# Interleaved rows for the stacked queries and keys, and a later slot for the second normalising and its router work

## The edit

It has three parts. First, the scratch layout is reordered so that the two heads of a pair stand in alternating rows 0 to 95: a store covers all 128 partitions (6 instead of 12 stores for q and for k in each period), a load of queries covers both heads (6 instead of 8 loads for each half), the loads of keys go to every second row, the score matmul contracts 96 rows, and the tiles of the queries are no longer set to zero first. Second, the second normalising on POOL moves from slot 12, ahead of the split of the second half of the values in slot 13, to slot 14 behind it. Third, the transposes of its result move from slots 14 and 15 to slots 12 and 13 of the next period, the router product from slot 12 to slot 15 of that period, the store of the normalised rows to slot 3 of the next period, and the router softmax to slots 2 to 4 one period later. `released` and `number` follow the order of `JOBS`.

```diff
--- before.py
+++ after.py
@@ -142,6 +142,10 @@
 VP = 3 * DH + 1
 NU = G * U
 LT, LE, LP, LO = 2, 3, 4, 5
+
+ROWS = 2 * 3 * DH
+STORES = DC * 3
+LOADS = DC * 3
 
 
 def attention(nc, c, a, x2_dram, xln_dram, q_dram, k_dram):
@@ -222,15 +226,17 @@
         x2_v = x2_dram.rearrange("(g b) p d -> g p b d", b=GB)
         xln_v = xln_dram.rearrange("(g b) p d -> g p b d", b=GB)
 
-        write_v = {n: dram.rearrange("g c e n d j t -> g c n e (d j) t") for n, dram in (("q", q_dram), ("k", k_dram))}
-        read_v = {n: dram.rearrange("g c e n d j t -> g c e (n d) j t") for n, dram in (("q", q_dram), ("k", k_dram))}
+
+        write_v = {n: dram.rearrange("g c d n e j t -> g c n d (e j) t") for n, dram in (("q", q_dram), ("k", k_dram))}
+        read_q = q_dram.rearrange("g c d n e j t -> g c (d n e) j t")
+        read_k = k_dram.rearrange("g c d n e j t -> g c e (d n) j t")
 
         STACK = {"q": (0, 1, 0), "k": (0, 0, 1)}
 
 
         JOBS = ((0, "xnT", 0, 0), (1, "xnT", 0, 1), (2, "k", 0, 0), (3, "k", 0, 1), (4, "q", 0, 0), (5, "q", 0, 1),
                 (6, "oT", -2, 0), (7, "oT", -2, 1), (8, "v", 0, 0), (9, "wo", -2, 0), (10, "wo", -2, 1), (11, "v", 0, 1),
-                (12, "lg", -3, 0), (14, "xlnT", -2, 0), (15, "xlnT", -2, 1))
+                (12, "xlnT", -3, 0), (13, "xlnT", -3, 1), (15, "lg", -3, 0))
         jobs = [(r, s, kind, r + of, i) for r in range(G + 3) for s, kind, of, i in JOBS if 0 <= r + of < G]
         number = {(kind, g, i): j for j, (r, s, kind, g, i) in enumerate(jobs)}
         jobs_at = {}
@@ -253,7 +259,7 @@
             return [v3[:, g % 2, 2 * i:2 * i + 2, :, n * DH:(n + 1) * DH].rearrange("p b h d -> p (b h) d") for n in range(3)]
 
         def slots(step):
-            for r in range(-1, G + 3):
+            for r in range(-1, G + 4):
                 for s in range(U):
                     step(r, s, U * (r - 1) + s)
 
@@ -271,16 +277,15 @@
             sp.dma_start(bo[:], a["bo"].partition_broadcast(P)).then_inc(const_loaded, 16)
 
             def spread_half(g, half):
-                sp.wait_ge(q_stored, 192 * (g + 1))
-                sp.wait_ge(k_stored, 192 * (g + 1))
+                sp.wait_ge(q_stored, 16 * STORES * (g + 1))
+                sp.wait_ge(k_stored, 16 * STORES * (g + 1))
                 if g:
                     sp.wait_ge(score_full, (g - 1) * U + (half + 1) * U // 2)
                 t = slice(half * 2 * S, (half + 1) * 2 * S)
                 for ch in range(DC):
+                    sp.dma_start(raw(qs[half][0:ROWS, ch]), read_q[g % 2, ch][:, :, t]).then_inc(spread[half], 16)
                     for e in range(2):
-                        rows = slice(e * 64, e * 64 + 3 * DH)
-                        sp.dma_start(raw(qs[half][rows, ch]), read_v["q"][g % 2, ch, e][:, :, t]).then_inc(spread[half], 16)
-                        sp.dma_start(raw(kb[half][rows, ch, :, e, :]), read_v["k"][g % 2, ch, e][:, :, t]).then_inc(spread[half], 16)
+                        sp.dma_start(raw(kb[half][e:ROWS:2, ch, :, e, :]), read_k[g % 2, ch, e][:, :, t]).then_inc(spread[half], 16)
 
             def step(r, s, n):
                 if s == 0:
@@ -306,19 +311,18 @@
                         i = s - at
                         if r >= 2:
                             for half in range(2):
-                                sp.wait_ge(spread[half], 16 * 8 * (r - 1))
+                                sp.wait_ge(spread[half], 16 * LOADS * (r - 1))
                         sp.wait_ge(split, r * 2 + i + 1)
                         for n, x in enumerate(STACK[name]):
-                            for e in range(2):
-                                sp.dma_start(write_v[name][r % 2, i, n, e], raw(tile[e * 64:(e + 1) * 64, i, x])).then_inc(stored, 16)
+                            sp.dma_start(write_v[name][r % 2, i, n], raw(tile[:, i, x])).then_inc(stored, 16)
                 if s == 9 and 0 <= r < G:
                     spread_half(r, 0)
                 if s == 12 and 0 <= r - 2 < G:
                     sp.wait_ge(x2_ready, (r - 1) * 2)
                     sp.dma_start(x2_v[r - 2], x2[:]).then_inc(x2_stored, 16)
-                if s == 14 and 0 <= r - 2 < G:
-                    sp.wait_ge(xln_ready, (r - 1) * GB)
-                    sp.dma_start(xln_v[r - 2], xln[:]).then_inc(xln_stored, 16)
+                if s == 3 and 0 <= r - 3 < G:
+                    sp.wait_ge(xln_ready, (r - 2) * GB)
+                    sp.dma_start(xln_v[r - 3], xln[:]).then_inc(xln_stored, 16)
 
             sp.wait_ge(fixed, 3)
             slots(step)
@@ -328,7 +332,6 @@
         @block.gpsimd
         def _(pool):
             for i in range(2):
-                nc.gpsimd.memset(qs[i][:].bitcast(F32), 0.0)
                 nc.gpsimd.memset(kb[i][:].bitcast(F32), 0.0)
             nc.gpsimd.memset(eps[:], EPS).then_inc(fixed, 1)
             nc.gpsimd.memset(minus_half[:], -0.5).then_inc(fixed, 1)
@@ -372,11 +375,6 @@
                     if r >= 0:
                         pool.wait_ge(xnT_full, (r + 1) * 2)
                     normalise(x_in, xn, 0, r + 1, stats_ready, rstd_link, xn_ready)
-                if s == 12 and 0 <= r - 2 < G:
-                    if r > 2:
-                        pool.wait_ge(xln_stored, (r - 2) * 16)
-                        pool.wait_ge(xlnT_full, (r - 2) * 2)
-                    normalise(x2, xln, 1, r - 2, stats2_ready, rstd2_link, xln_ready)
                 if s in (10, 13) and 0 <= r < G:
                     i = (s - 10) // 3
                     first, second, third = v_parts(r, i)
@@ -392,6 +390,11 @@
                     pool.wait_ge(v_link, link + 3)
                     nc.gpsimd.tensor_tensor(third, by_head(vr[:]), second, ALU.subtract).then_inc(v_ready, 1)
                     pool.wait_ge(v_ready, r * 2 + i + 1)
+                if s == 14 and 0 <= r - 2 < G:
+                    if r > 2:
+                        pool.wait_ge(xln_stored, (r - 2) * 16)
+                        pool.wait_ge(xlnT_full, (r - 2) * 2)
+                    normalise(x2, xln, 1, r - 2, stats2_ready, rstd2_link, xln_ready)
 
             slots(step)
 
@@ -406,12 +409,12 @@
                 g, b, m = u // U, u % U // UB, u % UB
                 half, ch, t = b // 2, m // 2, slice((b % 2) * S, (b % 2 + 1) * S)
                 if u % (U // 2) == 0:
-                    pe.wait_ge(spread[half], 16 * 8 * (g + 1))
+                    pe.wait_ge(spread[half], 16 * LOADS * (g + 1))
                 if u >= 2:
                     pe.wait_ge(negs_ready, u - 1)
                 for i in range(2):
                     j = (m % 2) * 2 + i
-                    end = nc.tensor.matmul(score_ps[u % 2][:, 2 * i:2 * i + 2, :], qs[half][:, ch, j, t], kb[half][:, ch, j, :, t],
+                    end = nc.tensor.matmul(score_ps[u % 2][:, 2 * i:2 * i + 2, :], qs[half][0:ROWS, ch, j, t], kb[half][0:ROWS, ch, j, :, t],
                                            start=True, stop=True)
                 end.then_inc(score_full, 1)
 
@@ -531,12 +534,12 @@
                 if kind == "k":
                     act.wait_ge(k_full, g * 2 + i + 1)
                     if g:
-                        act.wait_ge(k_stored, 192 * g)
+                        act.wait_ge(k_stored, 16 * STORES * g)
                     nc.scalar.activation(kx[:, i, 0, :], ps[:], ACT.Identity, bias=bqk[:, 1, i:i + 1]).then_inc(khi_ready, 1)
                 if kind == "q":
                     act.wait_ge(q_full, g * 2 + i + 1)
                     if g:
-                        act.wait_ge(q_stored, 192 * g)
+                        act.wait_ge(q_stored, 16 * STORES * g)
                     nc.scalar.activation(qx[:, i, 0, :], ps[:], ACT.Identity, bias=bqk[:, 0, i:i + 1]).then_inc(qhi_ready, 1)
                 if kind == "oT":
                     act.wait_ge(oT_full, g * 2 + i + 1)
@@ -567,8 +570,8 @@
                     read(*what)
                 if 0 <= n < NU:
                     exps(n)
-                if s == 14 and r - 3 in (3, 7, 11, 15):
-                    act.wait_ge(lgx_ready, (r + 1) // 4)
+                if s == 3 and r - 4 in (3, 7, 11, 15):
+                    act.wait_ge(lgx_ready, r // 4)
                     nc.scalar.activation(lgx[:], lgx[:], ACT.Exp).then_inc(lg_out, 1)
 
             slots(step)
@@ -681,10 +684,10 @@
                     if r >= 0:
                         dve.wait_ge(xn_ready, (r + 1) * GB)
                     norm(x_in, 0, norm_at[0, r + 1], stats_ready)
-                if s == 14 and r - 3 in (3, 7, 11, 15):
-                    softmax((r - 3) // 4)
-                if s == 15 and r - 3 in (3, 7, 11, 15):
-                    softmax_end((r - 3) // 4)
+                if s == 2 and r - 4 in (3, 7, 11, 15):
+                    softmax((r - 4) // 4)
+                if s == 4 and r - 4 in (3, 7, 11, 15):
+                    softmax_end((r - 4) // 4)
 
             slots(step)
 
@@ -1301,8 +1304,8 @@
 def program(nc, a, y_dram):
```

(6 more changed lines are left out.)

## The computation

```python
def _L0_xattn_ref(x, y, mask, Wq, bq, Wk, bk, Wv, bv, Wo, bo):
    q = x @ Wq.T + bq; k = y @ Wk.T + bk; v = y @ Wv.T + bv      # then split into 16 heads of 16
    score = jnp.einsum('bqhd,bkhd->bhqk', q, k) / np.sqrt(HEAD)
    score = score + (1.0 - mask[:, None, :, :]) * -1000000000.0
    attn = jax.nn.softmax(score, axis=-1)
    out = jnp.einsum('bhqk,bkhd->bqhd', attn, v).reshape(B, Sq, D)
    return out @ Wo.T + bo

def _L0_ffn_ref(x, gate_w, w_gate, w_up, w_down):
    affinity = jnp.transpose(jax.nn.softmax(jnp.einsum('bsd,ed->bse', x, gate_w), axis=-1), (0, 2, 1))
    gating, idx = jax.lax.top_k(affinity, k)                     # k = 32
    x_in = x[bidx, idx]
    h = jax.nn.silu(jnp.einsum('bekd,eid->beki', x_in, w_gate)) * jnp.einsum('bekd,eid->beki', x_in, w_up)
    x_e = jnp.einsum('beki,edi->bekd', h, w_down)
    return jnp.zeros_like(x).at[bidx, idx].add(gating[..., None] * x_e)

x = x + jnp.tanh(g_xattn[0]) * _L0_xattn_ref(_layernorm(x), ctx_1024, mask, ...)
x = x + jnp.tanh(g_ffn[0]) * _L0_ffn_ref(_layernorm(x), ...)
```

## Baseline

| what | value |
|---|---|
| median of 3 runs | 2012.51 us (2011.91 to 2014.81) |
| the profiled execution: its time, its span | 2017.43 us, 2015.7 us |
| PE busy | 1776.8 us (88% of the span) |
| DVE busy | 1477.6 us (73%) |
| ACT busy | 1054.9 us (52%) |
| POOL busy | 633.0 us (31%) |
| granted PE clock, mean | 0.936 of full speed |
| store to scratch, q and k (L313) | 192 DMAs each of 128 KB |
| load from scratch, q and k (L282, L283) | 128 DMAs each of 192 KB |

### One profiled run, no edit

How to read it: one execution, slowest core, us unless ns; L and a number is a source line. 1 busy time by engine, 2 the same in 40 slices (tenths; PEclk the granted TensorE clock), 3 DMA queues, 4 the chain that set the end, 5 groups by cost and what they waited for, 6 DMA issues and landing times.

```text
span 2015.7 us, 36730 instructions
## 1 busy us (share of the span) xinstructions
PE 1776.8 (88%) x11912; PEld 1541.8 (76%) x11912; DVE 1477.6 (73%) x4543; ACT 1054.9 (52%) x2216; POOL 633.0 (31%) x775
## 2 busy tenths in 40 slices
PE   2578888888888874499999999999999999999994
PEld 1467777777777763488888888888888888888883
DVE  2588888888888873377776887776878766777654
ACT  1578787778877862334444354443444433444322
POOL 5355566665566542221211122110222201111000
PEclk9789998988998976699999999999999999999996
DMA  4999999999999943443535456353564534555315
GB/s 126 186 200 214 222 221 204 210 217 207 211 231 203 187 102 125 158 136 121 194 116 167 147 190 227 132 159 124 192 221 158 183 115 158 172 165 175 109 49 182
DMA packets 241388, 343.34 MB, mean 170 GB/s; under 512 B 20912, under 2 KB 185904, under 8 KB 239152
## 3 DMA queue, kind: packets, MB, share of 16 engines
q1 hardware_dynamic: 241200, 341.01, 62.8%
HBM read 231.88 MB, written 109.05 MB: 169 GB/s over the span
## 4 chain that ended last, share of the span: by engine, by line
PE 56%; DVE 1%; DMA 1%; SPq 1%; POOL 1%; ACT 0%; issue 0%; DVEq 0%; ACTq 0%
PE e_y L954 6%; PE e_y L953 6%; PE e_y L952 6%; PE e_g L935 6%; PE e_g L936 6%; PE e_g L937 6%; PE e_u L935 6%; PE e_u L937 6%; PE e_u L936 6%; PE e_beside L972 2%; PE e_beside L994 2%; POOL e_xlo L1127 1%; SPq L875 0%; DMA y<-e_cy 0%; PE e_beside L979 0%
## 5 line engine op out<-in xcount | busy, mean ns | idle before, releaser
L1100 ACT ACTIVATE e_hh<-e_g 128x512 f32<-128x512 f32 x256 | 153.1, 598 | 531.8 <-PE e_g L937 531.7
L1277 DVE TENSOR_TENSOR e_hh<-e_u,e_hh 128x512 f32<-128x512 f32 x256 | 176.7, 690 | 285.2 <-PE e_u L937 284.4
L514 ACT ACTIVATE a_prob<-a_negs,a_negmax 128x128 f32<-128x128 f32 x1024 | 326.1, 394 | 78.2 <-DVE a_negmax L592 78.0
L1121 POOL TENSOR_TENSOR e_xr<-e_xf,e_xr 128x256 fp32r<-128x256 f32 x128 | 110.4, 893 | 646.2 <-ACT e_xr L1023 646.2
L953 PE MATMUL e_y<-e_wlo,e_hhi 128*128 128x256 f32 x1024 | 289.7, 283 | 0.0
L954 PE MATMUL e_y<-e_whi,e_hlo 128*128 128x256 f32 x1024 | 289.5, 283 | 0.0
L952 PE MATMUL e_y<-e_whi,e_hhi 128*128 128x256 f32 x1024 | 288.7, 282 | 0.7 <-DVE e_hlo L1283 0.6
L1191 DVE TENSOR_TENSOR e_wlo<-e_stage,e_whi 128x1024 fp32r<-128x1024 f32 x192 | 243.9, 1271 | 6.2 <-ACT e_whi L1017 6.1
L592 DVE CUSTOM_DVE_ANT_0 a_negs<-a_score,a_far 128x128 f32<-128x128 f32 x1024 | 233.9, 284 | 0.3 <-issue 0.3
L1017 ACT ACTIVATE e_whi<-e_stage 128x1024 fp32r<-128x1024 f32 x192 | 202.0, 1053 | 41.6 <-DMA e_stage<-wu 41.6
L601 DVE TENSOR_TENSOR a_pT<-a_pT_ps,a_pT 128x512 f16<-128x512 f32 x256 | 176.3, 689 | 55.3 <-ACT a_pT L522 53.9
(11 more groups left out here) (140 smaller groups left out, 3690.3 us busy)
## 6 DMA issues: line engine op xcount, KB each, us to landing
e_stage<-wg SPq DMA_DIRECT2D x64, 512.0 KB, 6.2
e_stage<-wu SPq DMA_DIRECT2D x64, 512.0 KB, 5.4
e_stage<-wd SPq DMA_DIRECT2D x64, 512.0 KB, 5.3
k_scratch<-a_kx SPq DMA_DIRECT2D x192, 128.0 KB, 4.9
q_scratch<-a_qx SPq DMA_DIRECT2D x192, 128.0 KB, 2.5
a_qs<-q_scratch SPq DMA_DIRECT2D x128, 192.0 KB, 6.8
a_kb<-k_scratch SPq DMA_DIRECT2D x128, 192.0 KB, 7.2
rows_in<-e_gx SPq DMA_DIRECT2D x16, 1024.0 KB, 4.0
```

The costliest lines, as they stand in the source:

```text
L514: end = nc.scalar.activation(prob[:, u % 4, h, :], negs[:, u % 2, h, :], ACT.Exp, scale=-1.0, bias=negmax[:, u % 2, h:h + 1])
L1277: nc.vector.tensor_tensor(hh[:, t % 2, :], u_ps[t % 2][:], hh[:, t % 2, :], ALU.mult).then_inc(hh_ready, 1)
```

## Timing with the edit

New time over old: 0.9681, so faster.

| kernel | median | range | runs |
|---|---|---|---|
| before | 2012.76 us | 2011.91 to 2014.81 | 4 |
| changed | 1949.41 us | 1946.38 to 1950.47 | 4 |

The ratio is 0.9681, with a 95% interval of 0.9665 to 0.9698: the changed kernel is 3.2% faster. Its profiled execution took 1946.38 us, with a span of 1944.7 us, the one of before 2017.43 and 2015.7 us; the two traces are 71.0 us apart, the medians 63.4 us.

What follows compares the result with a forecast made beforehand. No engine was taken to fill the 44 us attention period; PE's wait for POOL's normalising was the steady cost. 2012.5 - 60 - 3.6 - 3 gave about 1946 us, with 2 us allowed for the drain: 1948 us, range 1928 to 1985.

Steps and rivals of the forecast that it cites:

- The slot move: Attention part: transposes a period later end PE's wait for POOL's second normalising, saving 4 us in 15 periods, 60 us.
- The interleaved rows: Prologue: six store issues instead of twelve shorten the first wait for the keys' round trip, 21.2 us, by about 3 us.
- the memsets: Prologue: one memset of 1.8 us on each of two query tiles goes, ahead of the first load, saving 3.6 us.
- The rival of the forecast: Attention periods: if DMA share 0.97 is a real limit, PE waits for keys instead, about 2025 us; chance of slower 0.05.
- The 96 contraction rows: Attention score matmuls: 96 rows instead of 128 save nothing, since the same columns stream.
- Periods of 39.5 to 40 us: Attention part: expected period after the change, from 44 us, not down to 38 us.
- The next limit: Attention part: once the wait for POOL goes, 38 us of DVE and PE work per period comes next.
- The expert part: Expert part of the kernel: claimed not to change.
- the drain: End of the attention part: 2 us allowed because jobs now come later.

## Review

### Why the time was predicted right and its cause was not

The forecast was 1948 us (1928 to 1985), the measured time is 1949.41 us. The sum closes, but one of its steps is wrong, and that the total came out is in part luck: the saving that was put down to one part of the change needed the other part too, which had been taken in for another reason. By the profiled executions, which lie 71.0 us apart and not 63.4, the steady part gained 2.7 us less than forecast and the prologue 6.8 us more.

**What made the kernel faster.** In each period two things that PE needs came within a few microseconds of each other: the rows that POOL normalises, for which PE waited 4.3 us, and the next group's queries and keys, which go to DRAM and back and which that wait hid. The change removes both delays: PE asks for the rows a period later, and the round trip of the keys takes about 23 us, from the first store to the last landing, where it took about 30 us. The moved slots alone took 2043.25 us, 28 us more than before; the interleaved rows alone took 1997.5 us, 17 us less; both together took 1949.41 us. The parts add up to 11 us lost, the whole gains 63 us. So about 74 us belong to neither part but to the pair. About half of that hangs on one choice, where the router product stands: with it one slot earlier, the moved slots alone took 2004.57 us. The changed kernel was not run with it there.

**The slot move was said to save 4 us a period, 60 us in all, by itself. This step failed.** The size was nearly right (the 16 periods of the attention part became 57.3 us shorter in all), the owner was wrong. With the transposes a period later and nothing else changed, PE no longer waited for POOL and waited 4.1 us for the keys instead, 48.7 us in 12 periods. In one period of the kernel before, the keys landed at about 403 to 405 us and the normalised rows were ready at 405.6 us, and the waits showed only the second.

**The interleaved rows were given 3 us, for the prologue's round trip.** They were worth 8.4 us there (the first wait for the keys fell from 21.2 to 12.8 us). With the 4.1 us of the memsets and of what hung on them (the first normalising began at 18.3 us, not at 22.4 us) and 0.9 us of the first key projection (5.2 us before, 4.3 us after), the prologue gained 13.4 us, where 6.6 us had been put in the sum. The larger part, unseen, was that in the steady periods they make the slot move pay: without them it lost 28 us, with them the keys land some 4 us before PE asks.

**The rival of the forecast, a DMA limit read from the share of 0.97, was the right worry.** It said that the 4 us would only change their name into a wait for the keys, and with the moved slots alone they did. What sets the time there is the order of work on one queue, the one from which SP issues the DMAs: stores issued, landed, loads issued, landed. In one period with the moved slots alone it took 31.2 us from the first store to PE's scores, and the DMA share fell to 0.44 between stores and loads, so the DMA engines were not the limit all the time, though in the wait itself it was 1.10 to 1.15. In the changed kernel it took about 23 us. Of the 8 us between them 6 us are the issuing of the stores, 24 small ones in 17 us against 12 large ones in 11 us; the rest is in the loads, 5.1 against 4.1 us to issue and about 7 against 5 us for the last one to land. SP mostly needs about 0.65 us for each load, of 192 KB or of 384 KB, about 0.7 us for a store of 128 KB and, in the period read, 0.85 to 0.96 us for one of 256 KB.

The Trainium skill, page "Trainium Kernel Development and Optimization", section "Key Constraints", says that DMAs issued from the SP, ACT and POOL queues run on the same 16 engines and that issuing from several saves only the issue time of the sequencer. With the moved slots alone that issue time lay on the critical loop. No run here issued from a second queue. The page "DMA: Bandwidth & Descriptors" of the Trainium skill, section "Rules for kernel authors", advises 128 partitions and one large transfer in place of many small ones. The traces agree: the prologue's stores of queries moved 204 GB/s with 64 partitions each and 324 GB/s with 128.

With the old stores and loads, the moved slots and the router product in slot 14 the DMA share was 1.00 and the kernel took 2004.57 us, less than the kernel before at 0.98. So the share alone didn't tell where the limit was.

**Why the slot move alone is slower than before, and not equal to it.** The stall moved from slot 14 to the scores of slot 15, and the router product moved right behind it. PE's granted clock after the stall was at the lower of its two levels, 1.2 GHz; the router product took 3.56 us and not 1.93 us, and all of it lies between the arrival of the keys and the next stores. The loop became 46.4 us long in the period that was read. With the router product one slot earlier, ahead of the stall, the kernel took 2004.57 us, 39 us less, at 41.7 us a period.

**What held.** The 96 contraction rows saved nothing that can be seen in a score matmul: the shortest took 276 ns with 96 rows and 274 ns with 128, the median 356 and 365 ns. With the rows alone 16 periods gained 7.9 us, which no run splits further. Periods of 39.5 to 40 us were expected, 38.8 us were measured (621.3 us in 16). The next limit was named rightly: PE's two largest waits for DVE between 60 and 720 us grew from 11.7 and 8.0 us to 27.0 and 22.7 us. The expert part did not change (1171.7 and 1171.8 us), and the drain lost nothing where 2 us had been allowed. Moving the normalising from slot 12 to slot 14 has no share: with it back in slot 12 the kernel took 1949.85 us.

**What stays open.** Two things are not shown. One is how the cost of the stores splits between their number, their 64 partitions and the DMA engines that carry them. Two more kernels, with the new rows and the changed slots, had 24 stores of 64 partitions: 2015.99 us with the 12 loads of the changed kernel and 2035.55 us with 16. But their stores raised the semaphore 9 times each and not 16 times, the DMA share was 0.51 in a stretch of such stores where the kernel before had 0.95, and after the last store it took 4.2 us until the loads could go, where it takes 1.8 us in the old rows. They show that slower stores bring the wait back, not which property of them does. The other is whether the old rows could run at the changed kernel's 38.8 us a period at all. The old rows take about 42 us of DMA time a period (a share of 0.98 in 42.4 us), the new ones about 32 us (0.82 in 38.8 us), and the shortest period reached with the old rows was 41.7 us, at a share of 1.00. A limit of the DMA engines somewhat below that is not ruled out.

### What to carry to other kernels

A wait that the profile names is the one that ended last; before it is put in a sum, look at when everything else that the next step needs was ready, above all what comes back from DRAM. Where a kernel stores and reloads data in each period, write the loop down with its times (stores issued, landed, loads issued, landed, compute up to the next store) and compare it with the period: the busy share of the DMA engines alone says little about it. Fewer and larger DMAs shorten such a loop, and a job put ahead of the stall is nearly free, where behind it it lengthens the loop at a slow clock. When a DMA is cut in two for an experiment, check that the halves still move at the old rate: here they did not, and two runs lost part of their meaning.

### What the runs showed of the hardware

PE's slow clock after a stall lasted very different times for stalls of about the same size. In the kernel before, PE waited 4.42 us and its transposes were back at 0.60 us some 3.7 us after it resumed. With the moved slots alone it waited 3.85 us and stayed at the lower level until about 425 us, more than 10 us after it resumed at 414.46:

```profile
412.00:416.00 4.00, 1.54 (x8) 1.48 (x9) 2.48 (x19) 2.32 (x7) 3.74 (x6) 0.51 1.10 291
416.00:420.00 4.00, 4.00 (x26) 4.00 (x25) 1.51 (x7) 0.74 (x3) 3.46 (x4) 0.50 1.12 270
420.00:424.00 4.00, 4.00 (x33) 3.88 (x32) 2.67 (x19) 3.23 (x11) 0.00 (x0) 0.50 1.15 184
424.00:428.00 4.00, 4.00 (x28) 3.03 (x25) 2.75 (x15) 3.07 (x9) 0.40 (x1) 0.79 1.19 187
```

The last numbers of each row are clock, DMA share and GB/s: the clock stood at 0.50 through eight microseconds in which PE was busy all the time. The page "TensorE: Matmul & The Clock Gate" of the Trainium skill says in Part 1 that the activity of PE releases the clock again. The row of 424 us agrees in direction. Why it took longer here than before was not tested.

A DMA share above 1 in these rows, up to 1.19, goes with 187 GB/s, and a share of 0.62 with 174 GB/s elsewhere (405 to 409 us of the kernel before). The share is the time that packets took, and does not tell how much more the engines could move.

Two kinds of DMA, both of 128 KB and 64 partitions, behaved differently by where they wrote. Stores into the old scratch layout raised their semaphore 16 times each and ran at a share of 0.95 and 204 GB/s; stores of the same size into 8 of the 16 rows `d` that a head has in the new one raised it 9 times each and ran at 0.51 and 166 GB/s. That half of the DMA engines carried the latter is read from these numbers; no view shows the engines one by one.
